# Other orders of work in four stages of a decoder block: first row, row loop, first cross steps, last rows

**Profiler page.** The page is one execution under the profiler, slowest core; times in us unless marked ns, Lnnn a source line. Parts: engine busy times, 40 slices in busy tenths (PEclk is TensorE's granted clock), DMA queues, the critical chain, the costliest instruction groups (busy, mean ns, idle before and its releaser), DMA issues.

```text
span 945.2 us, 17557 instructions
## 1 busy us (share of the span) xinstructions
PE 915.2 (97%) x5496; PEld 788.4 (83%) x5504; DVE 726.0 (77%) x1559; ACT 607.4 (64%) x2230; POOL 566.9 (60%) x600
## 2 busy tenths in 40 slices
PE   8899998989999999999999999999999999999987
PEld 7677776778888888888888888888888888888776
DVE  7788888667777777777777777777777777789985
ACT  4788887557566756666666567666755675665540
POOL 7532323349656855685578557646865686468742
PEclk9999999999999999999999999999999999999999
DMA  5000120166665666566557655665566556654431
GB/s 213 12 12 13 24 79 12 34 220 218 208 213 165 194 212 205 156 218 203 177 170 232 207 172 172 224 202 156 180 219 212 164 167 212 217 170 150 141 128 57
DMA packets 101164, 149.84 MB, mean 159 GB/s; under 512 B 11856, under 2 KB 77392, under 8 KB 98896
## 3 DMA queue, kind: packets, MB, share of 16 engines
q1 hardware_dynamic: 101072, 148.71, 49.3%
HBM read 87.85 MB, written 60.82 MB: 157 GB/s over the span
## 4 chain that ended last, share of the span: by engine, by line
PE 69%; DVE 4%; POOL 3%; ACT 2%; DMA 1%; issue 1%; SPq 0%; DVEq 0%; POOLq 0%
PE ps_q L74 17%; PE ps_kv L74 17%; PE ps_y L74 17%; PE ps_s L74 8%; PE ps_o L74 8%; POOL wo_lo L1186 1%; POOL pT_raw L1198 1%; ACT ps_s L1273 1%; PE ps_f L74 1%; DMA raw_wkv<-in_x_wkv 1%; DVE neg_max L1352 0%; DVE p L1364 0%; POOL qT_lo L1191 0%; DVE p_blocks L1368 0%; DVE x L1379 0%
## 5 line engine op out<-in xcount | busy, mean ns | idle before, releaser
L1273 ACT ACTIVATE ps_s<-ps_s,bias,q_rms 128x256 f32<-128x256 f32 x256 | 136.6, 534 | 138.2 <-DVE bias L1356 138.2
L1191 POOL TENSOR_TENSOR qT_lo<-qk_raw,qT_hi 128x512 fp32r<-128x512 f32 x64 | 84.8, 1325 | 201.9 <-ACT qT_hi L1285 201.9
L1198 POOL TENSOR_TENSOR pT_raw<-pT_raw,pT_hi_sb 128x1024 fp32r<-128x1024 f32 x63 | 151.7, 2408 | 6.0 <-ACT pT_hi_sb L1279 5.6
L125 ACT ACTIVATE q_squares<-ps_q 128x128 bf16<-128x128 f32 x256 | 67.4, 277 | 109.7 <-DVE qk_blocks L151 109.7
L74 PE MATMUL ps_y<-wo_hi,oT_hi 128*128 128x512 f32 x252 | 99.7, 395 | 4.0 <-DVE oT_lo L1383 4.0
L74 PE MATMUL ps_q<-wq_hi,xT_hi 128*128 128x512 f32 x256 | 101.3, 396 | 0.7 <-PEq L205 0.7
L74 PE MATMUL ps_q<-wq_lo,xT_hi 128*128 128x512 f32 x256 | 101.5, 396 | 0.0
L1368 DVE STREAM_TRANSPOSE p_blocks<-p 128x512 f32<-128x512 f32 x128 | 91.1, 712 | 13.3
L74 PE MATMUL ps_q<-wq_hi,xT_lo 128*128 128x512 f32 x256 | 101.0, 395 | 0.0
L74 PE MATMUL ps_y<-wo_hi,oT_lo 128*128 128x512 f32 x252 | 99.3, 394 | 0.0
L74 PE MATMUL ps_y<-wo_lo,oT_hi 128*128 128x512 f32 x252 | 99.0, 393 | 0.0
(11 more groups left out here) (261 smaller groups left out, 2916.1 us busy)
## 6 DMA issues: line engine op xcount, KB each, us to landing
p_scratch<-p_blocks SPq DMA_DIRECT2D x64, 512.0 KB, 3.0
pT_raw<-p_scratch SPq DMA_DIRECT2D x256, 128.0 KB, 3.0
qk_scratch<-qk_blocks SPq DMA_DIRECT2D x64, 384.0 KB, 3.5
qk_raw<-qk_scratch SPq DMA_DIRECT2D x256, 96.0 KB, 3.0
raw_wq<-in_x_wq SPq DMA_DIRECT2D x8, 1024.0 KB, 7.8
raw_wo<-in_x_wo SPq DMA_DIRECT2D x8, 1024.0 KB, 7.8
raw_wkv<-in_x_wkv SPq DMA_DIRECT2D x8, 512.0 KB, 4.9
ctx_raw<-in_ctxT SPq DMA_DIRECT2D x8, 256.0 KB, 2.6
```

Source lines behind the costliest of these rows:

```text
L125: i = act.activation(x["q_squares"][:, g, :], x["ps_q"][:, g * XD:(g + 1) * XD], ACT.Square, scale=XD ** -0.5, accum_out=x["q_mean"][:, g: ...
L1191: pool.tensor_tensor(qT[1][:].rearrange("p g (i c) -> p g i c", i=4), qk_raw[s % 2][:, :, 0:XG, :].rearrange("p i g c -> p g i c"), f32(qT ...
L1198: pool.tensor_tensor(raw, f32(raw), f32(pT_hi_sb[:].rearrange("p i t x -> p (i t x)")), ALU.subtract).then_inc(pT_lo, 1)
L1273: e = act.activation(scores, scores, ACT.Exp, bias=bias[:, g:g + 1], scale=q_rms[:, s % 4, g:g + 1], accum_out=total[:, g:g + 1])
```

**Old kernel.**

| what | before |
|---|---|
| time, median of 3 (lowest to highest) | 947.81 us (946.51 to 948.13) |
| profiled execution: its own time, its span | 946.93 us, 945.2 us |
| mean granted TensorE clock | 0.994 |
| busy share of the span: TensorE, VectorE, ScalarE, GpSimd | 97%, 77%, 64%, 60% |
| TensorE busy in 0 to 50 us | 42.51 of 50 us |
| TensorE busy in 100 to 150 us (rows of self-attention) | 48.20 of 50 us |
| TensorE busy in 190 to 210 us (first cross steps) | 17.13 of 20 us |
| TensorE busy in 260 to 800 us (most of cross-attention) | 540.00 of 540 us |
| TensorE busy in 900 to 930 us | 27.70 of 30 us |
| TensorE busy from 930 us to the end of the span | 9.67 of 15.2 us |

**Reference program.**

```python
x = x + _L0_attn_ref(_layernorm(x), Wq, Wk, Wv, Wo)              # 32 heads of 16, 8 key heads, rotary tables, causal
x = x + _L0_xattn_ref(_layernorm(x), ctx, Wq, Wk, Wv, Wo, ...)   # 32 heads of 128, 8 key heads
x = x + _L0_ffn_ref(_layernorm(x), weight_q4, scale, bias)       # 512 -> 512, weights of 4 bits

# cross-attention, of one row of x
kv = concatenate([ctx, x])                   # 256 keys
q, k = rms_norm(x @ Wq) * q_w, rms_norm(kv @ Wk) * k_w
out = softmax(q @ k.T / sqrt(128)) @ (kv @ Wv) @ Wo
```

**Patch.** No operation on the data is left out or added but for the place of the last sum: the bias is now added into the row itself (`acc`), and the result is stored from there, where two spare buffers (`base`, `y`) served before. All else is order, and which engine does it.

- First row: the queries' first half is rotated ahead of the second row's normalisation; its tiles, the key tiles and the first scores come on TensorE in another order with the second row's projections; the output weight's high part is copied by GpSimd instead of ScalarE; statistics of later rows come elsewhere.
- Rows: VectorE takes `maxima(n, 5)` ahead of `key_tiles(n + 1)`.
- First cross steps: the sums of step 2 come ahead of its blocked queries (`SUMS_FIRST`); the key-value weight of head 1 is made high in step 1, not 0, and made low in one go in step 1; the queries and keys of step 1 are made high and low before the loop's step 0 does its probabilities.
- Last rows: linear rows, transposes, normalisations and output parts in other orders.

```diff
+SUMS_FIRST = 2
 def step_query_sums(act, x, s):
-    act.wait_ge(x["q_blocked"], s + 1)
+    act.wait_ge(x["q_ps" if s == SUMS_FIRST else "q_blocked"], s + 1)
 def step_queries_blocked(dve, x, s):
-    dve.wait_ge(x["q_ps"], s + 1)
+    dve.wait_ge(x["q_mean_ok" if s == SUMS_FIRST else "q_ps"], s + 1)
...
 # self-attention, GpSimd
-            def output_weights_low():
+            def output_weights():
+                pool.wait_ge(wo_in, 16)
+                for g in range(G):
+                    i = pool.tensor_copy(wo[0][:, g, :], raw_qo[:, g, :])
+                i.then_inc(wo_hi, 1)
                 pool.wait_ge(wo_hi, 1)
...
 # self-attention, ScalarE
                 if n == -1:
+                    queries_high(0, 0)
                     xn_high(1)
-                    queries_high(0, 0)
-                    act.wait_ge(wo_in, 16)
-                    act.activation(wo[0][:], raw_qo[:], ACT.Copy).then_inc(wo_hi, 1)
-                    queries_high(0, 1)
...
                 if n == -1:
+                    queries_high(0, 1)
                     exps(0, 0)
...
 # self-attention, VectorE
-                if after:
+                if now:
+                    maxima(n, 5)
+                if after and now:
                     key_tiles(n + 1)
-                if now:
-                    maxima(n, 5)
...
 # self-attention, TensorE
             xn_transposed(1)
...
+            query_tiles(0, 0)
+            query_tiles(0, 1)
+            key_tiles(0)
             project_keys_values(1)
             pe.wait_ge(consts, 2)
+            scores(0, 0)
+            scores(0, 1)
+            second_row_queries(0)
+            query_tiles(0, 2)
+            scores(0, 2)
+            second_row_queries(1)
...
 # cross-attention, GpSimd
-                if j < LAST and b in (0, 1):
+                if s == 1:
+                    weights_low(wkv[1], raw_wkv, (0, 1), wkv_hi, wkv_lo, 1)
+                    weights_low(wkv[1], raw_wkv, (2, 3), wkv_hi, wkv_lo, 1)
+                if 0 < j < LAST and b in (0, 1):
                     weights_low(wkv[(j + 1) % 2], raw_wkv, (2 * b, 2 * b + 1), wkv_hi, wkv_lo, j + 1)
...
 # cross-attention, ScalarE
+            act.wait_ge(s_ps, 2)
+            queries_keys_high(1)
             for s in range(STEPS):
                 j, b = divmod(s, B)
-                if j < LAST and b == 0:
+                if j < LAST and b == (0 if j else 1):
                     weights_high(wkv[(j + 1) % 2], raw_wkv, wkv_in, j + 1, wkv_hi)
...
 # linear layer: bias and result in the row
-                pool.tensor_tensor(base[:, b % 2, :], acc[:, b, :], f_bias[:], ALU.add).then_inc(base_ok, 1)
+                pool.tensor_tensor(acc[:, b, :], acc[:, b, :], f_bias[:], ALU.add).then_inc(base_ok, 1)
...
-                dve.tensor_tensor(y[:, b % 2, :], ps_f[b % 2][:], base[:, b % 2, :], ALU.add).then_inc(out_ok, 1)
+                dve.tensor_tensor(acc[:, b, :], ps_f[b % 2][:], acc[:, b, :], ALU.add).then_inc(out_ok, 1)
...
 # TensorE behind the last step
+            linear(3, (0,))
             values(STEPS - 2)
-            linear(3)
             xn_transposed(4)
+            linear(3, (1,))
             project_output(STEPS - 2)
+            xn_transposed(5)
             last_values()
-            xn_transposed(5)
             linear(4)
+            xn_transposed(6)
             last_output()
             linear(5)
-            xn_transposed(6)
+            xn_transposed(7)
             linear(6)
-            xn_transposed(7)
             last_linear()
```

More of the change, by code:

```diff
@@ L394, in _ @@
             rotate_queries(0, 1)
-            rstd_1(2, slice(2, 4))
-            def output_weights_low():
+            def output_weights():
[3 more added lines that the diff above has]
+                i.then_inc(wo_hi, 1)
                 pool.wait_ge(wo_hi, 1)
@@ L408, in _ @@
                     rotate_keys(m)
-                if m == 1:
-                    rstd_1(3, slice(4, 6))
                 if m < B:
                     rotate_queries(m)
+                if m == 1:
+                    rstd_1(2, slice(2, 4))
                 if m <= B:
@@ L417, in _ @@
                 if m == 1:
-                    output_weights_low()
+                    output_weights()
+                    rstd_1(3, slice(4, 6))
                     rstd_1(4, slice(6, B))
@@ L428, in _ @@
             step_k_rms(pool, mem, 1)
-            step_q_rms(pool, mem, 1)
         @block.scalar
@@ L504, in _ @@
                     exps(n, 4)
-                if n == -1:
-                    key_tiles(0)
                 if after:
                     query_tiles(n + 1, 0)
-                if after and now:
                     key_tiles(n + 1)
@@ L678, in _ @@
             statistics(range(1, 2))
+            dve.wait_ge(tab_in, 32)
+            rope_queries(0, 0)
             normalised(1)
-            dve.wait_ge(tab_in, 32)
             for n in range(-1, B + 1):
@@ L683, in _ @@
                 if n == -1:
-                    rope_queries(0, 0)
                     rope_keys(0)
-                    xn_low(1)
                     pad_values(0)
                     queries_low(0, 0)
+                    xn_low(1)
                     rope_queries(0, 1)
+                    key_tiles(0)
+                    maxima(0, 0)
+                    queries_low(0, 1)
+                    maxima(0, 1)
+                    rope_keys(1)
+                    pad_values(1)
+                    maxima(0, 2)
+                    rope_queries(1)
+                    dve.wait_ge(x_in, 16)
+                    statistics(range(2, 4))
                 elif after and now and n > 0:
@@ L707, in _ @@
                     xn_low(n + 2)
[L708 to L711, removed]
-                if after:
-                    key_tiles(n + 1)
                 if now:
                     maxima(n, 5)
+                if after and now:
+                    key_tiles(n + 1)
                 if n >= 1:
@@ L727, in _ @@
                 if n == 0:
+                    statistics(range(4, 6))
                     statistics(range(6, B))
@@ L733, in _ @@
                     cross_weights_high(0)
-                if later:
+                if later and now:
                     rope_keys(n + 2)
[L736 to L739, removed]
                 if after and now:
@@ L749, in _ @@
                     pad_values(n + 2)
-                if n == -1:
-                    rope_queries(1)
                 if now:
@@ L757, in _ @@
                     step_queries_blocked(dve, mem, 0)
-                if after:
+                if after and now:
                     maxima(n + 1, 2)
-                if n == -1:
-                    statistics(range(4, 6))
                 if n == B - 2:
@@ L1001, in _ @@
                     project_queries(n + 2)
+                if after and now:
+                    scores(n + 1, 2)
                 if after:
-                    scores(n + 1, 2)
                     query_tiles(n + 1, 3)
@@ L1077, in cross_attention_and_linear @@
         xnT = [[wkv[0][x][:, :, i * S:(i + 1) * S] for x in range(2)] for i in range(2)]
-        base, y = (raw_wq[:, 2 * i:2 * i + 2, :] for i in range(2))
         acc, xT, cT, ident, minus_half = mem["x"], mem["xT"], mem["cT"], mem["ident"], mem["minus_half"]
@@ L1141, in store @@
                 sp.wait_ge(out_ok, b + 1)
-                sp.dma_start(io["out"][b], y[:, b % 2, :]).then_inc(stored[b % 2], 16)
+                sp.dma_start(io["out"][b], acc[:, b, :]).then_inc(stored[b % 2], 16)
             step_queries_keys_in(sp, mem, io, 1)
@@ L1223, in row_and_bias @@
                     pool.wait_ge(bias_in, 16)
-                    pool.wait_ge(bits_ok, 1)
-                if b >= 2:
-                    pool.wait_ge(out_ok, b - 1)
-                pool.tensor_tensor(base[:, b % 2, :], acc[:, b, :], f_bias[:], ALU.add).then_inc(base_ok, 1)
+                pool.wait_ge(xn_ok, b + 1)
+                pool.tensor_tensor(acc[:, b, :], acc[:, b, :], f_bias[:], ALU.add).then_inc(base_ok, 1)
             queries_low(0)
             step_k_rms(pool, mem, 2)
+            step_q_rms(pool, mem, 1)
             step_q_rms(pool, mem, 2)
@@ L1235, in _ @@
                     row_rstd(b - 3)
-                if j < LAST and b in (0, 1):
+                if j == LAST and b == 7:
+                    row_and_bias(3)
+                if s == 1:
+                    weights_low(wkv[1], raw_wkv, (0, 1), wkv_hi, wkv_lo, 1)
+                    weights_low(wkv[1], raw_wkv, (2, 3), wkv_hi, wkv_lo, 1)
+                if 0 < j < LAST and b in (0, 1):
                     weights_low(wkv[(j + 1) % 2], raw_wkv, (2 * b, 2 * b + 1), wkv_hi, wkv_lo, j + 1)
@@ L1251, in _ @@
                     linear_weights(b)
-                    if b >= 5:
-                        row_and_bias(b - 5)
+                    if 4 <= b <= 6:
+                        row_and_bias(b - 4)
+            row_and_bias(4)
             row_rstd(5)
```

(48 more changed lines are left out.)

**Forecast.** TensorE never idles over the middle, so only its gaps in the first row, self-attention rows, first cross steps and tail can give time: 9.7 us, less a quarter, is 7.3 us, hence 940.5 us, range 936 to 946.

**Effect.** The kernel now needs 0.75% less time.

The changed kernel takes 939.34 us (median of 7, 937.22 to 944.2) against 947.85 us before (median of 7). The medians lie 8.5 us apart; the ratio of the two sets of executions is 0.9925, with a 95% interval of 0.9912 to 0.9938, which is a gain of 7.1 us (5.9 to 8.3). The profiled execution took 939.15 us, its span is 937.4 us (945.2 us before). The changed kernel's executions lie further apart than those of before; one of 937.22 us has a mean granted TensorE clock of 1.000, one of 943.17 us has 0.990.

The account below looks back on a forecast made before the run.

Parts of the forecast that it names:

- the term for the rows: Self-attention rows: maxima fit into VectorE's wait, freeing up to 1.4 us a row on ScalarE; 3 us won over eight rows.
- its own bound: Self-attention rows: TensorE's idle time bounds what is won, at 0.7 us a row.
- The first row: Start: with queries transposed by halves ahead of other work, first scores begin near 20 us instead of 21.59; 1.7 us.
- The first cross steps: Start of cross-attention: moving ScalarE's 1.06 us weight copy behind the exponentials of step 0 brings 2 us.
- The forecast's own warning: First cross steps: GpSimd's parts of the weight all fall in step 1 and may take back some of the 2 us.
- The tail: Last rows: last transpose ahead of the 3.03 us linear row, its copies under it, finer order before it; 3 us.
- gaps that move elsewhere: Whole kernel: these take a quarter of the 9.7 us sum, leaving 7.3 us.

**Why the prediction was right, and where its terms were wrong.**

The forecast of 940.5 us lies 1.2 us from the measured 939.34, but its terms did not come out as it put them.

**The main cause is the swap in the rows.** Put into the kernel before by itself, it brought 940.19 us, a ratio of 0.9914 (0.9889 to 0.9939), where the whole change has 0.9925 (0.9912 to 0.9938). The profiled executions of the kernel before and of that kernel with the swap alone had the same mean granted clock, 0.994. All the rest of the change together adds nothing that these runs can tell from zero. VectorE used to wait 0.99 us for ScalarE's half of the key tiles and only then took the sixth unit's maxima; ScalarE waited 1.42 us for these, and TensorE 0.8 us for the exponentials. With the maxima in VectorE's waiting time the distance of two rows fell from 19.72 to 18.59 us, in all seven kernels with the swap.

**The mechanism was foreseen, its size was not.** The forecast held that TensorE's idle time, 0.7 us a row, bounds the gain, and counted 3 us over eight rows, though eight times 0.7 is 5.6. The rows gave 1.13 us each: 5.66 us over five distances, and 6.29 us by the end of self-attention with the two lines traded alone. So the term for the rows is the one that failed, in two steps. It took a little over half of its own bound without a reason, and the bound itself does not hold: busy time is not a floor. Over five rows TensorE was busy for 94.27 of 98.60 us before and for 92.59 of 92.94 us after, with the same instructions; 3.98 us of the gain were idle time, 1.68 us counted as busy. In TensorE's records a projection lasts 0.28 us, but the next one starts 0.12 us behind it, and the four transposes take 0.96 us to the next scores where they start behind the wait, 0.79 us where they do not. The hole in the work was 1.13 us wide, and the profile calls 0.80 us of it idle.

**The first row was forecast to win 1.7 us and lost 2.2 us against the old one.** The first scores do start 0.89 us earlier, but by the fourth unit that is gone (its scores begin at 27.04 us, 27.12 before, and its maxima at 28.76 us, 27.91 before). TensorE then waits 1.0 us for the third row's normalisation and 1.7 us for the inverse totals, and the first residual sum comes at 52.40 us. With the old first row put back into the changed kernel it comes at 50.18 us. The forecast priced the start of the first scores and not the end of the row. VectorE reaches the inverse totals 2.20 us later than with the old first row, 1.45 us of it for the statistics of two more rows ahead of them. That these are the cause is argued: with four rows' statistics moved behind the inverse totals they stood ahead of the next maxima instead, and the sum came at 53.09 us.

**The first cross steps were forecast to win 2 us; in the profiled execution they lost 1.7 us.** The copy of the weight did leave the chain of waits, but the first probabilities' way through DRAM took its place: their write landed in 5.08 us and their read in 3.10 us, and TensorE waited 2.5 us for the low part that GpSimd makes of them. The forecast's own warning, that GpSimd's parts of the weight all fall in step 1, is not what held TensorE there, for GpSimd itself waited 1.06 us for the probabilities; these parts stand in the chain only where the next query weight was loaded later (the write landed in 2.9 us, and TensorE still waited 1.4 us). What the new order is worth differs between executions. From the last sum of self-attention to step 1's, the old order took 54.5 to 55.0 us in three kernels, each with a granted clock of 0.91 between 195 and 215 us. The new order took 56.3 and 56.0 us where the clock fell to 0.91 and 0.83, and 53.0 to 53.3 us in three executions where it stayed at 1.00. So the new order came out about 1.4 us dearer or 1.6 us cheaper than the old one. At the same clock, 0.91, it is dearer; no trace has the old order at 1.00, so how much of the 1.6 us is the clock's is not shown. Over the runs neither shows: with the old order put back, the changed kernel took 940.48 us, with an interval (0.9878 to 0.9939) that contains the changed kernel's.

**The tail came out as forecast**, 2.92 us against 3 us: with the old tail put back, the stretch from step 55 to the last result row grew from 92.34 to 95.19 us, and before it was 95.26 us. The transpose and its copies now run ahead of and under the linear row, as foreseen. Not foreseen was that the last normalisation would shrink from 1.29 to 0.56 us.

**The total was right in part by luck.** The forecast added 1.7, 3, 2 and 3 us and took a quarter off for gaps that move elsewhere: 7.3 us. In the profiled execution, against the kernel before, the first row cost 1.0 us, the next five rows gave 5.7, the first cross steps cost 1.7 and the tail gave 2.9; and the last two rows of self-attention gave 1.8 us, because the clock stayed at 1.00 there, where the kernel before and all six other variants ran at 0.93. The errors were opposite, and one gain was not the change's.

**What to carry to other kernels.**

When an engine waits for another's half of a job, look for an instruction behind that wait that is ready already and that someone else waits for; trading two lines gave the whole gain here. Price a reordering by the last event of the stage, not by the first that moves: the first row started 0.89 us earlier and ended about 2 us later. TensorE's idle time is a guide to what a stage can win and not a bound: compare the starts of its instructions around a wait with their spacing where nothing waits (1.08 against 0.12 us here).

**What the runs showed of the hardware.**

VectorE's normalisation, which reads one tensor in SBUF, took 1.29 us where GpSimd's bias addition had started 0.07 us before it (at 932.52 us, for 1.27 us), and 0.56 us where that addition, which now overwrites the normalisation's input, has to come behind it; with the old tail put back it took 1.30 us again. With four rows' statistics moved behind the first row's inverse totals, these totals were spread in 1.55 us beside GpSimd's work on the output weight, and with the old first row, clear of that work, in 0.43 us. The Trainium skill, "SBUF — State Buffer", section "Who interferes with whom", says that VectorE's copies and its instructions of one tensor and scalars (`tensor_scalar`) can run in a mode that uses the port pair shared with GpSimd, and that whoever issues first then has the pair for the whole instruction, while the other blocks. The trace agrees as to who loses: the addition, which started first, took 1.27 us, as in the changed kernel, where it comes behind the normalisation (1.28 us), and the normalisation took 1.29 us against 0.56. It does not show a block for the whole of the addition, for the normalisation ended 0.1 us behind it, not 0.56 us.

TensorE's clock fell to half in one execution and not in another of the same order of work. In the changed kernel TensorE was busy for 1.89 of 6 us from 206 to 212 us, and behind that the granted clock was 0.50, the level of 1.2 GHz, before it came back to 1.00:

```profile
206.00:208.00 2.00, 0.41 (x4) 0.39 (x4) 1.87 (x3) 0.70 (x5) 1.92 (x3) 1.00 1.02 305
208.00:210.00 2.00, 1.30 (x11) 1.09 (x10) 0.91 (x2) 1.22 (x2) 0.94 (x2) 1.00 0.71 287
210.00:212.00 2.00, 0.18 (x1) 0.18 (x2) 1.86 (x6) 2.00 (x9) 1.92 (x2) 0.88 0.74 194
212.00:214.00 2.00, 2.00 (x5) 1.61 (x6) 0.64 (x4) 2.00 (x6) 2.00 (x2) 0.50 0.81 223
```

With the old tail put back, and the same cross steps, it was busy for 3.29 of 6 us from 208 to 214 us, and the clock stayed at 1.00:

```profile
208.00:210.00 2.00, 1.08 (x8) 0.67 (x7) 1.68 (x3) 1.16 (x4) 1.92 (x3) 1.00 0.90 302
210.00:212.00 2.00, 1.10 (x10) 0.90 (x8) 1.75 (x4) 1.50 (x10) 1.70 (x2) 1.00 0.77 258
212.00:214.00 2.00, 1.11 (x5) 0.94 (x6) 1.56 (x6) 2.00 (x3) 1.92 (x3) 1.00 0.75 210
```

The two ways to step 1 differ by 3.3 us, 56.31 against 53.02 us; 1.5 us of that were there before the clock fell, as the landing of the first probabilities' write, 5.08 against 3.60 us. The changed kernel's seven executions fit such differences: the three of 941.91 to 944.2 us have mean clocks of 0.990 and 0.991, the four of 937.22 to 939.34 us 0.995 to 1.000. In which stretches the slower ones lost the clock is not recorded. The Trainium skill, "TensorE: Matmul & The Clock Gate", section "What's actually happening", says of the switch at a kernel's start that its place varies from run to run; the traces here show a fall in the middle of a kernel that comes in one execution and not in another, 0.91 against 1.00 over one stretch.
